# Attention with ALiBi bias: staging released by the last scores, and both turns moved behind the weighted sum

### What does this kernel compute?

```python
bias = slopes[:, None, None] * minimum(idx[None, :] - idx[:, None], 0)
scores = einsum('bhtd,bhsd->bhts', q, k) * scale + bias[None]
w = softmax(scores, axis=-1)
y = einsum('bhts,bhsd->bhtd', w, v)
return y @ W_proj + b_proj
```

### What does the change do?

The loads of queries and keys of a unit wait until the last scores of the unit that used the slot are in PSUM, where they waited for its last weighted sum; the load of the factor comes last, waits for the last diagonal product, and has a semaphore of its own, on which GpSimd waits. The turn of the outputs and the turn of the maxima come before the scores of their step, behind the weighted sum, on TensorE and in the order of the banks, and ScalarE's copies of them come before the step's exponentials. GpSimd's diagonal product waits for both exponentials of its step, and the weighted sum waits for the diagonal product alone.

```diff
-LOADS = 9
+LOADS = 8
...
+    factor_staged = [sem(f"factor_staged{r}") for r in range(RING)]
+    s_ready = sem("scores_in_psum")
+    d_ready = sem("diagonal_done")
...
     def stage(sp, t, v):
         u, slot = number(t, v), slot_of(v)
 
-        wait(sp, pv_done, (u - RING + 1) * NT)
-        sp.dma_start(factor[:, slot],
-                     factors[bass.ds(u % PAIRS, 1)].rearrange("o p a t -> (o p) a t")).then_inc(staged[slot], 16)
+        wait(sp, s_ready, (u - RING + 1) * (2 * NT))
         for a in range(2):
...
+        wait(sp, d_ready, (u - RING + 1) * NT)
+        sp.dma_start(
+            factor[:, slot],
+            factors[bass.ds(u % PAIRS, 1)].rearrange("o p a t -> (o p) a t")).then_inc(factor_staged[slot], 16)
...
             for i in range(NT):
-                row += [("s", i, 0), ("s", i, 1)]
+                turns = []
                 if i == Y_STEP and begins(v) and v:
-                    row.append(("y", 0, 0))
+                    turns.append(("y", 0, 0))
                 if i == MAX_STEP and v + 1 < UNITS:
-                    row.append(("m", 0, 0))
+                    turns.append(("m", 0, 0))
+                row += turns + [("s", i, 0), ("s", i, 1)]
...
-                        wait(pool, e_ready, u * TILE_STEPS + 2 * i + c + 1)
+                        if i == 0:
+                            pool.wait_ge(steps.factor_staged[slot], fill(t, v) * 16)
+                        pool.wait_ge(e_ready, u * TILE_STEPS + 2 * i + 2)
...
-                    pe.wait_ge(e_ready, u * TILE_STEPS + 2 * i + 2)
                     pe.wait_ge(d_ready, u * NT + i + 1)
...
                         ring_halves(t, v, i, 1)
-                        scores(t, v, i, 0)
-                        ring_halves(t, v, i, 2)
-                        scores(t, v, i, 1)
-                        ring_halves(t, v, i, 3)
                         if i == Y_STEP and begins(v) and v:
                             wait_pair(t, v, ("y", 0, 0))
                             turn_y(earlier(t, v), pair_of(v, ("y", 0, 0)))
                         if i == MAX_STEP and not beyond(t, v + 1):
                             wait_pair(t, v, ("m", 0, 0))
                             steps.turn_maxima(pe, t, v + 1, pair_of(v, ("m", 0, 0)))
+                        scores(t, v, i, 0)
+                        ring_halves(t, v, i, 2)
+                        scores(t, v, i, 1)
+                        ring_halves(t, v, i, 3)
...
                         for c in range(2):
+                            if c == 0 and i == Y_STEP and begins(v) and v:
+                                copy_yt(earlier(t, v), pair_of(v, ("y", 0, 0)))
+                            if c == 0 and i == MAX_STEP and not beyond(t, v + 1):
+                                steps.copy_maxima(act, t, v + 1, pair_of(v, ("m", 0, 0)))
                             n = 2 * i + c
...
-                        if i == Y_STEP and begins(v) and v:
-                            copy_yt(earlier(t, v), pair_of(v, ("y", 0, 0)))
-                        if i == MAX_STEP and not beyond(t, v + 1):
-                            steps.copy_maxima(act, t, v + 1, pair_of(v, ("m", 0, 0)))
```

More of the change, by code:

```diff
@@ L474, in unit_steps @@
     steps.v_zero = v_zero
+    steps.s_ready, steps.d_ready, steps.factor_staged = s_ready, d_ready, factor_staged
     steps.part_maxima, steps.half_used = part_maxima, half_used
@@ L940, in phase2 @@
         turned = tmp("turned", [P, 2, CHUNK])
-        s_ready = sem("scores_in_psum")
+        s_ready, d_ready = steps.s_ready, steps.d_ready
         e_ready = sem("exponentials")
-        d_ready = sem("diagonal_done")
         m_staged, v_staged, mt_copied = steps.m_staged, steps.v_staged, steps.mt_copied
```

### Where does the old version spend its time?

How to read it: one execution, slowest core, us unless ns; L and a number is a source line. 1 busy time by engine, 2 the same in 40 slices (tenths; PEclk the granted TensorE clock), 3 DMA queues, 4 the chain that set the end, 5 groups by cost and what they waited for, 6 DMA issues and landing times.

```text
span 926.4 us, 21350 instructions
## 1 busy us (share of the span) xinstructions
PE 810.4 (87%) x6444; PEld 329.4 (36%) x6444; DVE 808.4 (87%) x1472; ACT 593.4 (64%) x756; POOL 320.5 (35%) x543
## 2 busy tenths in 40 slices
PE   2789999898988898998888888889888888898886
PEld 1345566424323333333333333333333333333333
DVE  6998888787999999999999999999999999999932
ACT  4434433223777777777777777677777777777774
POOL 2235543321333333333333333333333333333331
PEclk9999999997999999999999999999999999999999
DMA  5244322201111111111111111111111111111002
GB/s 155 69 128 132 92 69 68 69 0 37 38 38 38 38 38 36 36 37 36 36 45 42 50 45 36 36 36 36 36 36 36 37 37 36 36 45 53 12 25 68
DMA packets 43558, 45.80 MB, mean 49 GB/s; under 512 B 7516, under 2 KB 32860, under 8 KB 43528
## 3 DMA queue, kind: packets, MB, share of 16 engines
q1 hardware_dynamic: 43528, 45.43, 17.2%
HBM read 30.33 MB, written 14.68 MB: 49 GB/s over the span
## 4 chain that ended last, share of the span: by engine, by line
PE 29%; DVE 22%; issue 11%; ACT 5%; SPq 4%; DMA 4%; DVEq 1%; POOL 0%; ACTq 0%; POOLq 0%
DVE negmax L416 21%; PE psum L1116 14%; PE psum L381 9%; ACT probs L1212 5%; DMA k_stage<-in_k_rows 4%; PE psum L1089 3%; SPq L360 1%; SPq L363 1%; PE psum L1151 1%; PE psum L1126 1%; SPq L362 1%; PE psum L457 1%; DVEq L415 1%; SPq L357 1%; SPq L367 1%
## 5 line engine op out<-in xcount | busy, mean ns | idle before, releaser
L416 DVE TENSOR_REDUCE negmax<-psum 128x1 f32<-128x512 f32 x976 | 610.8, 684 | 42.1 <-PE psum L381 37.9
L1212 ACT ACTIVATE probs<-psum 128x1024 f32<-128x1024 f32 x512 | 496.1, 1021 | 186.3 <-PE psum L1089 185.1
L381 PE MATMUL psum<-k_stage,q_stage 63*128 63x128 bf16 (+7 forms) x1792 | 354.4, 290 | 47.2 <-DMA k_stage<-in_k_rows 10.5
L1053 POOL TENSOR_TENSOR probs<-probs,factor 128x256 f32<-128x256 f32 x256 | 186.8, 730 | 459.1 <-ACT probs L1212 459.1
L1116 PE MATMUL psum<-probs,v_stage 128*32 128x512 f32 x2048 | 273.7, 606 | 2.2 <-POOL probs L1053 2.1
L381 PEld LDWEIGHTS psum<-k_stage,q_stage 63*128 63x128 bf16 (+1 forms) x1792 | 128.0, 94 | 360.1 <-DVE negmax L416 289.0
L1089 PE MATMUL psum<-q_stage,k_stage 63*128 63x128 bf16 (+7 forms) x1792 | 211.0, 287 | 1.3 <-DMA q_stage<-m_rows 0.9
L1089 PEld LDWEIGHTS psum<-q_stage,k_stage 63*128 63x128 bf16 (+1 forms) x1792 | 94.8, 95 | 37.7 <-ACT probs L1212 10.2
L588 POOL TENSOR_TENSOR hid<-relu 128x512 f32<-128x512 f32 x32 | 42.8, 1353 | 96.7 <-ACT relu L748 96.5
L744 ACT ACTIVATE relu<-psum,bcol 128x512 f32<-128x512 f32 x32 | 21.9, 686 | 82.3 <-PE psum L667 82.3
L1116 PEld LDWEIGHTS psum<-probs,v_stage 128*32 128x32 f32 x2048 | 40.6, 108 | 53.9 <-issue 45.2
(11 more groups left out here) (96 smaller groups left out, 455.8 us busy)
## 6 DMA issues: line engine op xcount, KB each, us to landing
k_stage<-k_parts SPq DMA_DIRECT2D x64, 192.0 KB
q_parts<-parts SPq DMA_DIRECT2D x48, 128.0 KB, 2.3
k_parts<-parts SPq DMA_DIRECT2D x48, 128.0 KB, 2.3
q_stage<-q_parts SPq DMA_DIRECT2D x64, 96.0 KB
factor<-in_factors SPq DMA_DIRECT2D x32, 128.0 KB
k_stage<-in_k_rows SPq DMA_DIRECT2D x64, 48.0 KB
acc<-in_x SPq DMA_DIRECT2D x4, 512.0 KB, 5.7
out<-acc SPq DMA_DIRECT2D x8, 256.0 KB, 2.3
```

The costliest lines, as they stand in the source:

```text
L381: ins = nc.tensor.matmul(psum[:, bank, s0 - h * 512:s1 - h * 512], q_stage[a * HB:a * HB + rows, slot, j * P:(j + 1) * P], k_stage[a * HB: ...
L416: nc.vector.tensor_reduce(negmax[:, slot_of(v), j, a, h:h + 1], psum[:, bank, :], AX_X, ALU.max, negate=True).then_inc(half_used, 1)
L1053: nc.gpsimd.tensor_tensor(tile, tile, factor[:, slot], ALU.mult).then_inc(d_ready, 1)
L1212: nc.scalar.activation(probs[:, n % PROBS], psum[:, bank:bank + 2, :], ACT.Exp).then_inc(e_ready, 1)
```

### How long did it take before?

| what | value |
|---|---|
| median of 3 runs | 930.33 us (928.65 to 932.87) |
| the profiled execution: its own time | 928.4 us |
| the profiled execution: its span in the trace | 926.4 us |
| PE (TensorE matmul) busy | 810.4 us, 87% of the span |
| DVE (VectorE) busy | 808.4 us, 87% |
| ACT (ScalarE) busy | 593.4 us, 64% |
| POOL (GpSimd) busy | 320.5 us, 35% |
| chain that ended last, largest shares | PE 29%, DVE 22%, issue 11%, ACT 5%, SPq 4%, DMA 4% |

### What was expected?

VectorE's row maxima were taken to bound the kernel; 1.3 us idle a unit over some 30 units gave 39 us, about 70% of it, 27 us, expected back: 904 us, 80% range 893 to 918.

### Did it help?

Change in run time: -3.8%.

| what | before | after |
|---|---|---|
| median time | 930.72 us (4 runs) | 895.01 us (4 runs, 893.22 to 896.27) |
| ratio, 95% interval | 1 | 0.9615 [0.9587, 0.9643] |
| profiled execution: own time; span | 928.4; 926.4 us | 896.27; 894.1 us |
| DVE busy, share of the span | 808.4 us, 87% | 803.5 us, 90% |
| PE busy, share of the span | 810.4 us, 87% | 820.2 us, 92% |

The kernel became 35.7 us faster. In the changed kernel the row maxima stand in L421, TensorE's scores for them, with the queries on the partitions, in L386, the turn of the maxima in L462, the weighted sum in L1123, the scores with the keys on the partitions in L1097, the turn of the outputs in L1133 and the exponentials in L1223.

A forecast was written before the change was run, and what follows sets the result against it.

The forecast's parts named there:

- That VectorE sets the pace, and that its idle time is what can be won: From 300 to 850 us VectorE's 813 row maxima set the pace, 21.65 us a unit, with 1.3 us idle a unit.
- The turn waits for its bank behind the scores, and finds it free behind the weighted sum: Turn of the maxima: waits 20.5 us over 26 turns for its bank; a 0.62 us VectorE gap follows; moving it avoids this.
- The turn of the outputs gains in the same way: Every third unit: moving this turn gains like the turn of the maxima, though its four transposes and copy stay.
- Staging: Loads for a unit: starting about 3.5 us sooner, they end TensorE's 0.88 us wait and VectorE's 0.42 us loss.
- The dropped wait is worth little: Weighted sum's dropped wait: little gain, since with it in place VectorE already runs without gaps for 19 maxima.
- The size: Whole kernel: 1.3 us a unit over some 30 units is 39 us, of which 27 us were expected back.
- the share of 70% of 39 us: Discount on the summed VectorE idle time: about 70%, 27 us, comes back, since joins, output turns and first waits remain.
- The way to a slower time: Turn of the maxima: GpSimd's chain a microsecond later makes TensorE wait every unit, about 937 us; slower had chance 0.04.

### Why was the prediction right?

The main cause of the 35.7 us is that VectorE, which needs 32 row maxima a unit at 0.62 us, no longer stands idle between them. Its idle time before the maxima fell from 42.1 to 8.6 us over the whole span, by 33.5 us. In six further kernels, each with a part of the change or with a part taken back, this idle time and the time from the first to the last unit moved together. The largest part is the turn of the maxima: moved behind the weighted sum by itself it made the kernel 908.82 us, 19.7 us less than the kernel before that ran beside it.

**That VectorE sets the pace, and that its idle time is what can be won: right.** (The prediction calls the scores that VectorE waits for key-side; the releaser in the row is L381, the scores with the queries on the partitions.) Over a window of 520 us it took 815 maxima after the change and 769 before, and the runs of maxima, at 0.62 us each, did not become quicker; only the gaps went.

**The turn waits for its bank behind the scores, and finds it free behind the weighted sum: right.** Its wait of 20.5 us over 26 turns fell to nothing. Moved one place earlier, in front of the weighted sum, it waited 0.67 us for GpSimd's parts, VectorE idled 0.91 us in that unit and the kernel took 919.83 us, 24.8 us more than the changed kernel; so it is the wait, not the work of the turn, that costs, and the new order of the banks, which that kernel keeps, does not bring the gain by itself.

**The turn of the outputs gains in the same way: right.** The kernel with both turns moved took 899.37 us, 9.5 us less than with the turn of the maxima alone; 5.1 us of this is idle time of VectorE that went, and most of the rest, by the profiles, is a longer first phase in the execution of the latter. Of its gaps of 0.50 and 0.62 us in three units one of 0.44 us is left, behind four transposes that take TensorE 0.66 us.

**Staging: right that its wait goes, silent on which of two parts does it.** The prediction said that waiting for the last scores, with the factor moved to the end, starts the loads early enough. Staging alone made the kernel 922.42 us, 6 us less. With the release put back and only the order of the loads kept, the kernel took 895.17 us, as with both to within the noise, and the 31 units took 642.4 us, against 640.8 with both and 648.3 with neither. So 0.56 us, from the factor's issue at 506.78 to the first load of queries at 507.34 in the kernel before, is enough for VectorE in most units.

**The dropped wait is worth little: right.** With it put back, and the diagonal product's own wait with it, the kernel took 895.40 us, and the 31 units 640.9 us against 640.8.

**The size: 27 us forecast, 35.7 measured.** The step that was mis-sized is the share of 70% of 39 us, taken off for joins, output turns and first waits. From the first to the last of the 32 units the kernel before took 679.1 us and the changed one 640.8, so that 38.3 us came back, nearly all of the 39. The joins belong to VectorE's busy time and were never in the idle time that was counted; what is left of idle time before the maxima is 5.1 us in 520, 0.2 us a unit, where the discount kept 0.4. The sum also left out that maxima in an unbroken run overlap: their busy time fell by 3.5 us, from 610.8 to 607.3. The whole program gained less than the units, because in the execution profiled after the change the first phase was 4.7 us longer, at a lower clock, and the end 1.3 us; the prediction has nothing of this, and why the clock differed was not tried. That 895.0 us lies inside the stated range owes something to luck: without these 6 us it would be about 889 us, an estimate from the two profiles, and under the range.

**The way to a slower time did not come about.** GpSimd's last link ends at 506.30, while the weighted sum that started at 505.63 and takes 1.07 us still runs. The kernel with the turn in front of the sum shows what a wait of TensorE in every unit costs: about 25 us. At 919.83 us it still was faster than the kernel before, 928.25 us beside it, where the prediction had 937 us for such a case.

Another reading goes by the chain of work that ended last, in which transfers and their issuing had some 8%, 74 us of the 926.4. Taking them off the chain, with the staging alone, gave 6 us; and with the release put back in the changed kernel they still hold 7% of the chain at 895.17 us. In one unit of the kernel before the chain ran through issue and transfer from 506.78 to 513.36, 6.6 us, while TensorE stood idle for the transfer for 0.88 us of them and VectorE for 0.42: the chain counts the whole way of a transfer, also the part that the engines worked through.

The Trainium skill, page "Perfetto Trace Analysis", section "Optimization Strategy", advises to find the gaps on the engine being optimised and what ends them. This case's trace agrees: VectorE's gaps in three units, each with 0.07 us for the overlap that a lone maximum loses (0.42 and 0.22 us at the staging, three times 0.62 at the turn of the maxima, 0.51 and 0.62 at the turn of the outputs), forecast each part that was run alone from the kernel before to within 3 us (922, 902 and 909 us against 922.42, 899.37 and 908.82; over the 31 units gains of 8, 29 and 21 us were forecast and 9.5, 30.8 and 25.1 came). The Trainium skill, page "Perfetto Trace Analysis", section "Identifying the Most-Contended Engine", says that the busy share of TensorE's matmuls is not a good measure of how close it is to roofline. The trace agrees so far as it goes: TensorE's 87% before equalled VectorE's, and TensorE was not the limit, since the changed kernel runs it at 92%.

### What carries over to other kernels?

When one engine runs without slack, add up its own gaps by what ended them: each gap is worth about its length, whichever engine makes it, while a share of the chain that ended last is not a price. An instruction with a wait belongs, in the queue of an engine that works in order, behind a long piece of work whose inputs are ready and which covers the wait; one place too early (24.8 us here) cost as much as one too late (19.7 us). Among loads released together, issue first the one that is needed first. And where runs of one kernel differ by some us, take a small effect from the stretch that it acts on, not from the whole time.

### What did the runs show of the hardware that was not expected?

Taking one of two waits from the weighted sum left the issue time before it nearly where it was: 31.8 us over 151 times after, 32.9 over 156 with the wait put back, in the same 520 us. What that time consists of was not tried.

A stall of TensorE reaches VectorE larger or smaller than it is, by what stands behind it: 0.67 us of waiting with the sum right behind gave VectorE a gap of 0.91 us, while in the kernel before 0.88 us of waiting for a transfer gave one of 0.42 us. A wait of the weight loads alone, 0.32 us behind the turn's copy, gave none, since the matmuls ran on. The Trainium skill, page "TensorE: Matmul & The Clock Gate", section "Step-by-step: what each phase is for", says that only weight loads are pulled ahead and matmuls stay in program order. The trace agrees on the matmuls: in the kernel with the turn in front, the sum's start at 517.46, after the transpose at 517.30, and not in the 0.67 us for which it waited. The sum's weight loads start at 517.46 too, so this place shows none pulled ahead.

The granted clock of TensorE parted executions of the same first phase: from 50 to 100 us its mean was 0.98 to 0.99 in four of the profiled kernels and 0.93 to 0.94 in the other four, and the latter reached the first join some 5 us later. In the changed kernel it was 0.66 from 50 to 55 and from 60 to 65 us, a mean over stretches at 2.4 and at 1.2 GHz, behind rows of 5 us in which TensorE had been busy for 1.3 and 2.6 us. In the kernel before it fell once, to 0.77 and 0.89 in the rows from 45 to 55 us, and stayed at 1.00 from 55 to 65 us, though TensorE was busy for only 2.8 us of the first 5 of these. Two kernels that differ only by the turn of the outputs fall on either side, so it does not hang on the staging. What decides it was not tried.
